# Softmax normalisation of an attention block: per-token transposes and PSUM reads replaced by a trip of sums and reciprocals through DRAM

## The chip, the core and the metric

One core of a Trainium2 chip runs one program. The metric is the device time of one execution in microseconds (us). Engine names in the profile: PE is TensorE's matrix multiply and PEld its weight load, DVE is VectorE, ACT is ScalarE, POOL is GpSimd, SP is SyncE. SP computes nothing here; it issues DMA transfers in program order.

## The reference

The input x has 32 batches of 512 tokens with 256 channels. After a layer norm xn, the output is x + attention(xn) + experts(xn). The part that the change touches is the attention:

```
att = einsum('bhqd,bhkd->bhqk', q, k) / sqrt(16) + alibi and causal bias   # 16 heads of 16 channels
att = softmax(att)
y   = einsum('bhqk,bhkd->bhqd', att, v) -> [tokens, 256]
attention = y @ w_proj.T
```

The experts are a top-2 mixture of 8 experts with a fixed capacity per batch. They run in a later phase which the change leaves alone.

## The kernel before

Three phases follow each other: attention_phase (all 32 batches, up to about 1549 us), routing_phase, expert_phase. Only the first is touched. It is a software pipeline: one **turn** per batch, written by hand for each engine. A turn has 24 **points** (k = 0 to 23), three for each of the 8 pairs of heads. At each point PE computes a piece of the scores of the current batch i (scores, L890) and a piece of the products from which DVE takes row maxima for a pair four ahead, which from k = 12 on belongs to batch i+1 (score_maxima, L874). DVE takes the maxima (maximum, L566) and ACT the exponentials (exps, L732). These pieces share three double banks of PSUM (units) in rotation. PE's scores of point k wait for DVE's maxima of point k-2, and PE's maxima products for ACT's exponentials of point k-1, so no engine can be ahead of another by much more than one or two points.

Other work is hung on fixed points: Q and K of batch i+1 at k = 1, 3, 5, 7 (qk; ACT's high_qk, then DVE's low_qk one point later, L553), values at 9 and 11, the weighted sums of head group g (4 heads) at the points of SUMS_AT = (8, 14, 20, 2) and two points later (L909), the output projection of batch i-1 at 17 and 19 (project), transposes of x of batch i+2 at 21 and 23. The fourth head group of batch i-1 falls into the turn of batch i (k = 2 and 4).

The weighted sums land in ps_y with 32 partitions for each head: 16 rows of values and 16 equal rows of the softmax sum (the ones of v_ones), with the 512 tokens along the free axis. The way from there to the projection, for each group: ACT copies ps_y to y_sums (keep_y, L739); PE transposes it back into ps_y by four f32 transposes (turn_y, L919), so that tokens are on partitions; DVE takes a reciprocal of 16 sums in each partition (L588) and multiplies (L590, normalise, at points 13, 19 and, for groups 2 and 3, points 1 and 7 of the next turn). The next group's sums wait for y_normed. When all four groups are in y_nrm, POOL splits it into two f16 halves (split_y, L474 and L476), PE transposes each half (transpose_y, L796, k = 13 and 15), ACT and DVE copy the halves to yT (keep_yt, L697 and L598), and project uses them.

Orders that the argument follows:

- POOL's turn is place_v(i), split_y(i-1), root(i+2), split_x(i+2), in this order. root is the inverse square root of the layer norm of batch i+2: 16 small instructions (L448 to L455), each waiting for the one before. It starts from DVE's guess at k = 10 (L525).
- DVE's scale_x(i+2) (L534) runs behind the maxima of points 14 to 17. Its first call waits for the whole of root(i+2).
- SP's turn is stack_qk(i,3), load_x, load_res, load_share, store_q(i+1,0), rows_c(i,1), store_k(i+1,0), stack_qk(i+1,0), store_q(i+1,1), rows_c(i,2), store_k(i+1,1), stack_qk(i+1,1), rows_c(i,3), stack_qk(i+1,2), store_acc, rows_c(i+1,0), store_xhl. A wait of one holds all that follow. stack_qk waits until the stores of Q and K have landed (qk_stored) and, at the nop of L72, until the scores that use the old stack are done.

```
def turn(i, first=False, norm=True, front=True):      # POOL
    place_v(i)
    if not first:
        split_y(i - 1)
    if norm:
        root(i + 2)
        split_x(i + 2)
```

The turns are 0 (first), 1 to 29 in a loop, 30 (without the layer norm part) and 31 (without the part for batch i+1); then comes the tail for batch 31.

Of the kernel before, what the change touches and what calls it, by code (L numbers as in the profile page):

```python
# [26 lines left out]
P = 128  # L27
T, C = 512, 256
NT = T // P
# [56 lines left out]
def attention_phase(nc, top, x, waT, wpT, wr, w1, w2, c_mask, c_krows, c_ident, c_ident32, c_maskT, xhl_dram, acc_dram,  # L86
                    qk_dram, logits, scales):
# [6 lines left out]
    with ExitStack() as ctx:  # L94
# [22 lines left out]
        ident32 = sb("ident32", [P, P], F32)  # L117
# [20 lines left out]
        y_sums = sb("y_sums", [P, T], F32)  # L138
        y_rec = sb("y_rec", [P, NT, HPG], F32)
        y_nrm = sb("y_nrm", [P, NT, C], F32)  # L140
        y_hl = sb("y_hl", [P, 2, NT, C], F16)
# [20 lines left out]
        with nc.Block() as block:  # L162
            @block.sync
            def _(sp):
                sp.dma_start(xin[:], x_v[0]).then_inc(x_landed, 16)
                for dst, src in ((wa32[:], waT.rearrange("(c p) n -> p c n", p=P)),
                                 (wp32[:], wpT.rearrange("(c p) n -> p c n", p=P)),
                                 (wr32[:], wr.rearrange("(c p) n -> p c n", p=P)),
                                 (mask_q[:], c_mask), (ident[:], c_ident), (ident32[:], c_ident32),
# [11 lines left out]
                sp.wait_ge(s_w, 7 * 16)  # L181

            @block.vector
            def _(dve):
                dve.memset(q_row[:], 0.0)
                dve.memset(scales[:, M_1:M_2 + 1], 0.0)
                dve.wait_ge(s_w, 7 * 16)
# [91 lines left out]
        y_turned = sem("y_turned")  # L279
        y_rec_made = sem("y_rec_made")  # L280
        y_normed = sem("y_normed")
        y_split = sem("y_split")
        yt_ready = sem("yt_ready")
        yt_hi = sem("yt_hi")
        yt_lo = sem("yt_lo")
# [13 lines left out]
        Y_TURNED_AT = (13, 15)  # L299
# [31 lines left out]
        with nc.Block() as block:  # L331
            @block.sync
            def _(sp):
# [61 lines left out]
                def turn(i, first=False, norm=True, front=True):  # L395
# [23 lines left out]
                    if front:  # L419
                        rows_c(i + 1, 0)  # L420
                    if norm:
# [11 lines left out]
                run_turns(sp, turn)  # L433
                load_res(NB - 1)
                store_acc(NB - 1)
# [4 lines left out]
            def _(pool):  # L440
# [60 lines left out]
            def _(dve):  # L501
# [81 lines left out]
                def normalise(b, g):  # L583
# [1109 lines left out]
```

## Time and profile before

| | |
|---|---|
| Median of 3 runs | 2892.72 us (2889.48 to 2893.07) |
| The profiled execution | 2888.79 us |
| Its span in the trace | 2887.0 us |
| Busy share of the span | PE 88%, PEld 52%, DVE 70%, ACT 57%, POOL 21% |
| Mean granted clock of TensorE | 0.967 |
| DMA | 328.97 MB, mean 114 GB/s |

The span is what the trace covers, the execution's own time is 1.8 us more. Engine shares over the whole span mix phases with different limits, so the argument uses windows of the trace.

### The profile page before, as it was taken

The numbers are of one execution on the slowest core, as the hardware profiler recorded it, in microseconds if no ns is written. First come the engines' busy times: TensorE is split into PE (matmuls) and PEld (weight loads), VectorE is DVE, ScalarE is ACT, GpSimd is POOL, SyncE is SP. The second block draws the span as 40 slices with busy tenths as digits, with TensorE's granted clock in tenths as the row PEclk, the third lists the DMA queues.
The fourth block names the chain that finished last, engine by engine and source line by source line (L and its number), as shares of the span: only waits on it lengthen the run. The fifth ranks groups of instructions, "written<-read, shape, count | busy, mean of one in ns | idle before, by whom it ended". The sixth has DMA issues, their size and how long they took to land. (4 is left out here: it accounts for less than half of the span.)

```text
span 2887.0 us, 75344 instructions
## 1 busy us (share of the span) xinstructions
PE 2554.9 (88%) x25476; PEld 1504.8 (52%) x25476; DVE 2008.7 (70%) x6471; ACT 1652.2 (57%) x2455; POOL 601.0 (21%) x935
## 2 busy tenths in 40 slices
PE   2799999999999999999983299999999999999992
PEld 1354544545444444444541166666666666666661
DVE  3899999999999999999995833444444444444432
ACT  1566666666666666666664355555555555555550
POOL 2122221222222222222210000312121212222224
PEclk9899999999999999999996699999999999999996
DMA  2334344343433434344334511333333333333324
GB/s 89 104 115 142 112 140 133 113 144 106 146 122 122 139 111 146 113 134 135 115 99 155 161 44 48 109 104 107 99 110 95 109 101 107 107 106 106 100 77 133
DMA packets 255465, 328.97 MB, mean 114 GB/s; under 512 B 35098, under 2 KB 211786, under 8 KB 255178
## 3 DMA queue, kind: packets, MB, share of 16 engines
q1 hardware_dynamic: 243028, 293.43, 31.5%
q0 software_dynamic: 12288, 33.57, 4.0%
q8 instruction: 92, 1.51, 0.2%
q14 instruction: 57, 0.47, 0.1%
HBM read 204.15 MB, written 121.63 MB: 113 GB/s over the span
## 5 line engine op out<-in xcount | busy, mean ns | idle before, releaser
L566 DVE CUSTOM_DVE_ANT_0 units<-units,mask_q 128x384 f32<-128x384 f32 (+3 forms) x2048 | 950.9, 519 | 43.0 <-PE units L874 37.1
L732 ACT ACTIVATE probs<-units,scales 128x1024 f32<-128x1024 f32 (+1 forms) x768 | 741.9, 967 | 273.5 <-PE units L895 271.5
L1561 PE MATMUL ps_o<-w2s,hs 128*128 128x256 f16 (+1 forms) x4608 | 646.8, 275 | 4.2 <-DVE yo L1461 4.2
L1410 ACT ACTIVATE relu<-ps_h,b1s,scales 128x320 f32<-128x320 f32 x512 | 316.2, 618 | 463.6 <-PE ps_h L1548 452.6
L1452 DVE TENSOR_TENSOR hs<-relu,hs 128x640 f16<-128x640 f32 x256 | 211.2, 825 | 478.9 <-ACT hs L1410 478.9
L1561 PEld LDWEIGHTS ps_o<-w2s,hs 128*128 128x128 f16 (+1 forms) x4608 | 425.9, 101 | 176.3 <-issue 107.3
L1548 PE MATMUL ps_h<-xb,w1s 128*128 128x320 f16 x3072 | 505.3, 301 | 1.1 <-DVE xb L1435 0.7
L1370 POOL DMA_INDIRECT yg<-y_scratch,rows_q x256 | 261.3, 1021 | 1060.7 <-DMA y_scratch<-yo 542.9
L1548 PEld LDWEIGHTS ps_h<-xb,w1s 128*128 128x128 f16 x3072 | 268.8, 98 | 166.7 <-issue 77.9
L909 PE MATMUL ps_y<-probs,v_ones 128*32 128x512 f32 (+3 forms) x4096 | 330.9, 441 | 6.3 <-DVE y_nrm L590 6.3
L1410 ACT ACTIVATE hs<-ps_h,b1s,scales 128x320 f16<-128x320 f32 x512 | 312.0, 609 | 0.0
L890 PE MATMUL units<-q_st,k_st 53*128 53x512 f16 (+3 forms) x2048 | 296.0, 304 | 7.0 <-DMA q_st<-c_rows 4.1
L874 PE MATMUL units<-k_st,q_st 51*128 51x384 f16 (+3 forms) x2048 | 270.9, 302 | 33.9 <-ACT probs L732 20.2
L566 DVE DVE_READ_ACCUMULATOR2_ANT maxima<- 128x1 f32 x2048 | 290.9, 142 | 0.0
L895 PE MATMUL units<-maskT 64*128 64x64 bf16 (+1 forms) x4096 | 229.6, 202 | 0.0
L781 PE MATMUL ps_m<-xT,wa 128*128 128x512 f16 x768 | 192.6, 388 | 32.8 <-DVE xT L541 26.2
L895 PEld LDWEIGHTS units<-maskT 64*128 64x128 bf16 x4096 | 190.0, 96 | 50.4 <-issue 0.7
L1531 PE MATMUL ps_x<-place,xg 128*128 128x320 f16 x1024 | 164.0, 303 | 53.5 <-DMA xg<-xhl_scratch 48.5
L890 PEld LDWEIGHTS units<-q_st,k_st 53*128 53x128 f16 x2048 | 98.5, 93 | 188.3 <-issue 141.6
L909 PEld LDWEIGHTS ps_y<-probs,v_ones 128*32 128x32 f32 x4096 | 110.0, 109 | 157.6 <-issue 127.7
L1474 DVE SCALAR_TENSOR_TENSOR spare<-yg,weight,spare 128x256 f32<-128x256 f32 x256 | 106.9, 480 | 104.6 <-DMA spare<-acc_scratch 78.4
L705 ACT ACTIVATE qk_rows<-ps_m,scales 128x512 f16<-128x512 f32 x128 | 87.9, 687 | 122.8 <-PE ps_m L781 118.2
(137 smaller groups left out, 2427.0 us busy)
## 6 DMA issues: line engine op xcount, KB each, us to landing
qk_scratch<-qk_rows SPq DMA_DIRECT2D x128, 256.0 KB, 2.3
xg<-xhl_scratch SPq DMA_DIRECT2D x64, 512.0 KB, 3.9
q_st<-qk_scratch SPq DMA_DIRECT2D x256, 96.0 KB, 2.2
k_st<-qk_scratch SPq DMA_DIRECT2D x256, 96.0 KB, 2.2
xin<-x SPq DMA_DIRECT2D x32, 512.0 KB, 4.1
xhl_scratch<-xhl SPq DMA_DIRECT2D x32, 512.0 KB, 2.6
qk_scratch<-qk_rows SPq DMA_DIRECT2D x128, 128.0 KB, 2.0
w_share<-w SPq DMA_DIRECT2D x64, 256.0 KB, 5.0
```

Source lines behind the costliest of these rows:

```text
L566: last = dve.tensor_tensor_reduce(out=tile, in0=tile, in1=mask_q[:, T - n:T], scale=1.0, scalar=-3e38, op0=ALU.add, op1=ALU.max, accum_out ...
L732: act.activation(probs[:, g % 2, 2 * jj:2 * jj + 2, r * T:r * T + size], units[:, S_SLOT[r], :, 0:size], ACT.Exp, scale=sc(S_INV)).then_in ...
L781: last = pe.matmul(out, left(l, c), right(r, c), start=(n == 0), stop=(n == len(terms) - 1), skip_group_check=True)
L874: last = pe.matmul(units[:, M_SLOT[r], s, at:at + n], q_st[rows, pr, qt * P:n], k_st[rows, pr, 0:n], start=True, stop=True, skip_group_che ...
L890: pe.matmul(units[:, S_SLOT[r], s, at:at + size], k_st[rows, pr, kt * P:(kt + 1) * P], q_st[rows, pr, kt * P:T], start=True, stop=False, s ...
L895: last = pe.matmul(units[:, S_SLOT[r], s, at:at + n], maskT[rows, 1, half], maskT[rows, 0, half, 0:n], start=False, stop=(half == 1), skip ...
L909: last = pe.matmul(ps_y[32 * j:32 * j + 32, kt * P:T], v_ones[:, kt, g * HPG + j, :], probs[:, g % 2, j, P_OFF[kt]:P_OFF[kt] + T - kt * P] ...
L1370: pool.indirect_dma_start(yg[:, k, j], None, y_dram[odd], bass.IndirectOffsetOnAxis(ap=rows_q[:, k, bb, j:j + 1], axis=0)).then_inc(yg_lan ...
L1410: last = act.activation(dst, ps_h[:, k % H_BANKS, 0:GS], ACT.Relu, bias=b1s[:, e, m:m + 1], scale=sc(UP_SC))
L1452: dve.tensor_tensor(hs[:, half, 1, at:at + 2], relu[:, at:at + 2], hs[:, half, 0, at:at + 2], ALU.subtract).then_inc(h_lo, 1)
L1548: last = pe.matmul(ps_h[:, k % H_BANKS, 0:GS], w1s[:, l, c, e, at:at + P], xb[:, r, c, e].rearrange("p b s -> p (b s)"), start=(n == 0), s ...
L1561: last = pe.matmul(ps_o[0:hi - lo, t, 0:C], hs[:, half, l, k, lo:hi], w2s[:, r, half * MH + k, e], start=(half == 0 and k == 0 and n == 0) ...
```

## The change

The weighted sums stay as they come, with channels on partitions. ACT copies ps_y of each group to one of two buffers y_sums, and SP stores it to a DRAM scratch y_raw. When the four groups of a batch have landed, SP loads the 16 rows of sums spread over 128 partitions (64 values in each) and the value rows into y_cols [128, 2, 512]. DVE takes one reciprocal at k = 9, SP stores it to rec_scratch, and loads it back with each head's row repeated on its 16 partitions (y_recs). DVE multiplies once at k = 12, POOL splits straight into yT, and project at k = 17 follows. The f32 and f16 transposes of y, keep_yt on both engines and three of each four small normalise calls are gone. PE's weighted sums now wait for y_kept and no longer for y_normed.

```diff
@@ SP
+                def store_y(b, g):
+                    sp.wait_ge(y_kept, 4 * b + g + 1)
+                    sp.dma_start(y_raw[b, g], y_sums[:, g % 2]).then_inc(y_stored[g % 2], 16)
+
+                def load_y(b):
+
+                    for n in range(2):
+                        sp.wait_ge(y_stored[n], 32 * (b + 1))
+                    apart(sp)
+                    if not first_batch(b):
+                        sp.wait_ge(y_rec_made, b)
+                    parts = y_raw[b].rearrange("g (j s d) t -> s d (g j) t", j=HPG, s=2)
+                    sp.dma_start(sums[:], parts[1, 0].rearrange("h (e t) -> h e t", e=P // NH)).then_inc(sums_in, 16)
+                    if not first_batch(b):
+                        sp.wait_ge(y_split, 2 * b)
+                    apart(sp)
+                    for c in range(NC):
+                        values = y_raw[b, 2 * c:2 * c + 2].rearrange("g (j s d) t -> s (g j) d t", j=HPG, s=2)[0]
+                        sp.dma_start(y_cols[:, c], values).then_inc(y_in, 16)
+
+                def store_rec(b):
+                    sp.wait_ge(y_rec_made, b + 1)
+                    sp.dma_start(rec_dram[b].rearrange("h (e t) -> (h e) t", e=P // NH), y_rec[:]).then_inc(rec_stored, 16)
+
+                def load_rec(b):
+                    sp.wait_ge(rec_stored, 16 * (b + 1))
+                    if not first_batch(b):
+                        sp.wait_ge(y_normed, b)
+                    apart(sp)
+                    for c in range(NC):
+                        heads = rec_dram[b, HALF * c:HALF * c + HALF].rearrange("(h o) t -> h o t", o=1)
+                        sp.dma_start(y_recs[:, c], heads.to_broadcast([HALF, HD, T])).then_inc(recs_in, 16)
...
                     if front:
                         store_k(i + 1, 0)
                         stack_qk(i + 1, 0)
+                    if not first:
+                        store_y(i - 1, 3)
+                    if front:
                         store_q(i + 1, 1)
+                    if not first:
+                        load_y(i - 1)
                     rows_c(i, 2)
                     if front:
                         store_k(i + 1, 1)
+                    if not first:
+                        store_rec(i - 1)
+                    if front:
                         stack_qk(i + 1, 1)
+                    if not first:
+                        load_rec(i - 1)
+                    store_y(i, 0)
                     rows_c(i, 3)
+                    store_y(i, 1)
                     if front:
                         stack_qk(i + 1, 2)
                     if not first:
                         store_acc(i - 1)
                     if front:
                         rows_c(i + 1, 0)
+                    store_y(i, 2)
                     if norm:
                         store_xhl(i + 2)
@@ POOL
                 def split_y(b):
                     if not first_batch(b):
-                        pool.wait_ge(yt_ready, 2 * b)
-                    pool.wait_ge(y_normed, 4 * b + 4)
+                        pool.wait_ge(p_ready, 2 * b)
+                    pool.wait_ge(y_normed, b + 1)
                     apart(pool)
-                    pool.tensor_copy(y_hl[:, 0], y_nrm[:]).then_inc(y_split, 1)
+                    pool.tensor_copy(yT[:, 0], y_cols[:]).then_inc(y_split, 1)
                     pool.wait_ge(y_split, 2 * b + 1)
-                    pool.tensor_tensor(y_hl[:, 1], y_nrm[:], y_hl[:, 0], ALU.subtract).then_inc(y_split, 1)
+                    pool.tensor_tensor(yT[:, 1], y_cols[:], yT[:, 0], ALU.subtract).then_inc(y_split, 1)
@@ DVE
+                def reciprocals(b):
+                    dve.wait_ge(sums_in, 16 * (b + 1))
+                    if not first_batch(b):
+                        dve.wait_ge(rec_stored, 16 * b)
+                    dve.reciprocal(y_rec[:], sums[:]).then_inc(y_rec_made, 1)
+
+                def normalise(b):
+                    dve.wait_ge(y_in, 16 * NC * (b + 1))
+                    dve.wait_ge(recs_in, 16 * NC * (b + 1))
+                    apart(dve)
+                    dve.scalar_tensor_tensor(y_cols[:], y_cols[:], sc(Y_SC), y_recs[:], ALU.mult, ALU.mult).then_inc(y_normed, 1)
...
                     if not first:
-                        if k == 1:
-                            normalise(i - 1, 2)
-                        if k == 7:
-                            normalise(i - 1, 3)
-                        if k - 1 == Y_TURNED_AT[1]:
-                            keep_yt(i - 1)
+                        if k == 9:
+                            reciprocals(i - 1)
+                        if k == 12:
+                            normalise(i - 1)
                         if k - 1 in PROJECT_AT:
                             add_input(i - 1, PROJECT_AT.index(k - 1))
-                    if k in (13, 19):
-                        normalise(i, (13, 19).index(k))
@@ ACT
                 def keep_y(b, g):
                     act.wait_ge(pv_ready, 4 * b + g + 1)
-                    if g or not first_batch(b):
-                        act.wait_ge(y_turned, 4 * b + g)
-                    act.activation(y_sums[:], ps_y[:], ACT.Copy).then_inc(y_kept, 1)
+                    if g >= 2 or not first_batch(b):
+                        act.wait_ge(y_stored[g % 2], 16 * (2 * b + g // 2))
+                    act.activation(y_sums[:, g % 2], ps_y[:], ACT.Copy).then_inc(y_kept, 1)
@@ PE, weighted_sums
                         if g >= 1 or not first_batch(b):
-                            pe.wait_ge(y_normed, 4 * b + g)
+                            pe.wait_ge(y_kept, 4 * b + g)
```

Removed besides: turn_y and transpose_y on PE, keep_yt on ACT and DVE, the 128x128 f32 identity and its load. The tail after turn 31 runs keep_y(31,3), store_y, load_y, reciprocals, store_rec, load_rec, normalise, split_y and the two projections one after the other. POOL's order, DVE's scale_x and all points of Q, K, values and projection stay where they are.

## Rows read from the trace of the kernel before

**Rows 1.** Busy time of each engine in a window of the attention phase

```profile
...
core 0: us, PE busy (x) PEld busy (x) DVE busy (x) ACT busy (x) POOL busy (x), PEclk, DMA share, GB/s
400.00:800.00 400.00, 373.29 (x4619) 195.95 (x4613) 380.37 (x1505) 270.64 (x353) 91.62 (x187) 1.00 0.39 129
...
```

**Rows 2.** SyncE's instructions at L336: one per pass of the loop, with first and last start

```profile
...
L336 SPq MOVE xin<-x x29: 29/29/29, 133.8 to 1406.8; - x29
...
```

**Rows 3.** Groups of instructions, 400 to 1000 us: shape, count, busy us, mean ns, idle before

```profile
...
L919 PE MATMUL ps_y<-ident,y_sums 128*128 128x128 f32 x212 | 34.8, 286 | 0.0
...
L796 PE MATMUL ps_m<-ident,y_hl 128*128 128x128 f16 x208 | 16.1, 220 | 0.0
...
L598 DVE COPY yT<-ps_m 128x1024 f16<-128x1024 f16 x13 | 8.9, 686 | 0.0
...
```

**Rows 4.** Timeline of VectorE in one turn: start, duration, line, operation

```profile
...
592.55 0.75 DVE L553 SCALAR_TENSOR_TENSOR qk_rows<-ps_m,scales,qk_rows 128x512 f16<-128x512 f32 x1
...
603.17 0.24 DVE L588 RECIPROCAL y_rec<-ps_y 128x16 f32<-128x16 f32 x1
...
603.85 0.42 DVE L566 CUSTOM_DVE_ANT_0 units<-units,mask_q 128x256 f32<-128x256 f32 x1
...
606.57 0.57 DVE L566 CUSTOM_DVE_ANT_0 units<-units,mask_q 128x384 f32<-128x384 f32 x1
...
612.76 0.57 DVE L566 CUSTOM_DVE_ANT_0 units<-units,mask_q 128x384 f32<-128x384 f32 x1
...
616.96 0.41 DVE L534 TENSOR_SCALAR xs<-xin,mv,rstd 128x256 f32<-128x256 f32 x1
617.71 0.57 DVE L566 CUSTOM_DVE_ANT_0 units<-units,mask_q 128x384 f32<-128x384 f32 x1 [0.34 <-PE units L874]
...
```

**Rows 5.** Timeline of SyncE's DMA issues in the same turn

```profile
...
600.24 0.89 SPq L366 DMA_DIRECT2D q_st<-qk_scratch  x2
...
604.11 2.73 SPq L375 DMA_DIRECT2D q_st<-c_rows  x4
...
607.66 0.39 SPq L353 DMA_DIRECT2D qk_scratch<-qk_rows  x1
609.77 0.88 SPq L366 DMA_DIRECT2D q_st<-qk_scratch  x2
610.83 0.82 SPq L366 DMA_DIRECT2D k_st<-qk_scratch  x2
...
```

**Rows 6.** Transfers: the page's issues with landing times

```profile
...
qk_scratch<-qk_rows SPq DMA_DIRECT2D x128, 256.0 KB, 2.3
...
w_share<-w SPq DMA_DIRECT2D x64, 256.0 KB, 5.0
...
```

**Rows 7.** Landing of the 512 KB reads of acc_scratch issued at L1317

```profile
...
DMA to landing us min/median/max: 3.1/3.3/4.4
...
```

**Rows 8.** Single VectorE instructions of the routing phase, at L1187 and L1141

```profile
...
L1187 DVE SCALAR_TENSOR_TENSOR spare<-t x1: 1217/1217/1217, 1598.0 to 1598.0; 128x1024 f32<-128x1024 f32 x1
...
L1141 DVE RECIPROCAL one<-one x1: 953/953/953, 1560.4 to 1560.4; 128x128 f32<-128x128 f32 x1
...
```

**Rows 9.** Timeline of GpSimd in the turn of rows 4

```profile
...
604.06 1.04 POOL L474 CAST y_hl<-y_nrm 128x1024 f16<-128x1024 f32 x1 [5.22 <-DVE y_nrm L590]
605.18 2.14 POOL L476 TENSOR_TENSOR y_hl<-y_nrm,y_hl 128x1024 f16<-128x1024 f32 x1
610.93 0.20 POOL L448 TENSOR_TENSOR rstd<-rstd 128x4 f32<-128x4 f32 x1 [3.61 <-DVE rstd L525]
...
615.40 0.20 POOL L455 TENSOR_TENSOR rstd<-rstd 128x4 f32<-128x4 f32 x1
...
```

**Rows 10.** Timeline at the end of the attention phase: ScalarE, then VectorE

```profile
...
1534.10 0.60 ACT L739 ACTIVATE y_sums<-ps_y 128x512 f32<-128x512 f32 x1 [3.51 <-PE ps_y L909]
...
1546.79 0.75 DVE L607 SCALAR_TENSOR_TENSOR acc<-ps_m,scales,x_res 128x512 f32<-128x512 f32 x1 [1.58 <-PE ps_m L781]
...
```

**Rows 11.** A 2 us window in the last turns, for the granted clock (columns as rows 1)

```profile
...
1497.00:1499.00 2.00, 1.96 (x13) 0.63 (x17) 1.96 (x7) 0.83 (x2) 0.00 (x0) 0.50 0.93 348
...
```

More of the change, by code:

```diff
@@ L137, in attention_phase @@
         probs = sb("probs", [P, 2, HPG, P_LEN], F32)
[L138 to L141, printed above, removed]
+        y_sums = sb("y_sums", [P, 2, T], F32)
+        y_cols = sb("y_cols", [P, NC, T], F32)
+        sums = sb("sums", [P, NH * T // P], F32)
+        y_rec = sb("y_rec", [P, NH * T // P], F32)
+        y_recs = sb("y_recs", [P, NC, T], F32)
         yT = sb("yT", [P, 2, NC, T], F16)
@@ L278, in attention_phase @@
         y_kept = sem("y_kept")
-        y_turned = sem("y_turned")
+        y_stored = [sem(f"y_stored{n}") for n in range(2)]
+        y_in = sem("y_in")
+        sums_in = sem("sums_in")
         y_rec_made = sem("y_rec_made")
+        rec_stored = sem("rec_stored")
+        recs_in = sem("recs_in")
         y_normed = sem("y_normed")
         y_split = sem("y_split")
-        yt_ready = sem("yt_ready")
-        yt_hi = sem("yt_hi")
-        yt_lo = sem("yt_lo")
         xr_landed = sem("xr_landed")
@@ L433, in _ @@
                 run_turns(sp, turn)
+                store_y(NB - 1, 3)
+                load_y(NB - 1)
                 load_res(NB - 1)
+                store_rec(NB - 1)
+                load_rec(NB - 1)
                 store_acc(NB - 1)
@@ L681, in _ @@
                 run_turns(dve, turn)
-                normalise(NB - 1, 2)
-                normalise(NB - 1, 3)
-                keep_yt(NB - 1)
+                reciprocals(NB - 1)
+                normalise(NB - 1)
                 add_input(NB - 1, 0)
@@ L693, in keep_xt @@
                                    ).then_inc(xt_hi, 1)
-                def keep_yt(b):
-                    act.wait_ge(yt_ready, 2 * b + 1)
-                    act.activation(yT[:, 0], ps_m[:].bitcast(F16).rearrange("p (c t) -> p c t", c=NC), ACT.Copy
-                                   ).then_inc(yt_hi, 1)
                 def high_qk(b, n):
@@ L750, in evacuate @@
                             keep_y(i - 1, 3)
-                        if k - 1 == Y_TURNED_AT[0]:
-                            keep_yt(i - 1)
                     if norm and k - 1 == X_TURNED_AT[0]:
@@ L772, in _ @@
                 keep_y(NB - 1, 3)
-                keep_yt(NB - 1)
             @block.tensor
@@ L913, in weighted_sums @@
                         last.then_inc(pv_ready, 1)
-                def turn_y(b, g):
-                    pe.wait_ge(y_kept, 4 * b + g + 1)
-                    for j in range(NT):
-                        last = pe.transpose(ps_y[:, j * P:(j + 1) * P], y_sums[:, j * P:(j + 1) * P], ident32[:])
-                    last.then_inc(y_turned, 1)
                 def piece(i, k, first, norm, front):
@@ L940, in piece @@
                             weighted_sums(b, g, (k - SUMS_AT[g]) // 2)
-                        over = SUMS_AT[g] + 4
-                        if over < POINTS and k == over and not (late and first):
-                            turn_y(b, g)
-                        if over >= POINTS and k == over - POINTS and not first:
-                            turn_y(i - 1, g)
                 def turn(i, first=False, norm=True, front=True):
@@ L989, in _ @@
                 run_turns(pe, turn)
-                turn_y(NB - 1, 2)
                 for part in range(2):
                     weighted_sums(NB - 1, 3, part)
-                turn_y(NB - 1, 3)
-                for part in range(2):
-                    transpose_y(NB - 1, part, False)
                 for n in range(2):
-                    project(NB - 1, n)
+                    project(NB - 1, n, False)
 def routing_phase(nc, top, w1, b1T, w2, b2, c_tri, c_erank, c_erow, c_brow, logits, scales, pos_slot, weight, row_of,
@@ L1598, in program @@
     qk_dram = nc.dram_tensor("qk_scratch", [NB, 2, 2, 3, P, T], F16, kind="Internal").ap()
+    y_raw = nc.dram_tensor("y_raw", [NB, NG, P, T], F32, kind="Internal").ap()
+    rec_dram = nc.dram_tensor("rec_scratch", [NB, NH, T], F32, kind="Internal").ap()
     y_dram = [nc.dram_tensor(f"y_scratch{n}", [E * GS, C], F32, kind="Internal").ap() for n in range(2)]
```

57 lines of the change are left out of this document (15 added, 42 removed).

## The prediction

> **What bounds the kernel now.** I read the page's slices first: VectorE's digits stay at the top until the end of the attention, the only phase that the change touches, and fall to about half behind it. A window of this phase says how tight it is: VectorE is busy 380.4 of 400 us, PE's matmuls 373.3, ACT 270.6, POOL 91.6 [rows 1]. The loop issues one load of x per turn, 29 of them from 133.8 to 1406.8 us, so a turn takes 1273.0 / 28 = 45.46 us [rows 2]. VectorE has about 2 us of idle time in each, in crumbs such as 0.34 us at k = 15 [rows 4]. So VectorE sets the turn; any time that it stands still for over a few tenths is lost, as PE can run at most two points ahead. What decides is therefore where VectorE will wait, and for that I read its timeline beside SP's and POOL's in one turn [rows 4, 5, 9].
>
> **What goes.** VectorE: four small normalise calls, each 0.68 us from start to start of the next instruction (603.17 to 603.85) [rows 4], 2.72 us, and keep_yt, 0.69 us with an overlap of 0.08, so 0.60 [rows 3]. Together 3.3 us a turn. PE: 16 f32 and 16 f16 transposes, whose durations overlap; the rows' busy time is 34.8 + 16.1 us in 13.2 turns, 3.9 us a turn [rows 3]. It gives nothing by itself while VectorE is the bound. ACT loses a copy of about 1 us, also under cover of VectorE.
>
> **What comes on VectorE.** One reciprocal of 64 values in each partition. There is no row of that length: 16 values take 0.24 us [rows 4], 128 take 0.95 [rows 8]; in proportion 0.24 + 48 x 0.71 / 112 = 0.55 us (bounds 0.24 and 0.95). One multiplication of 128x1024 f32 with two inputs in SBUF: the same shape and instruction takes 1.22 us at L1187 [rows 8]. Net work on VectorE: -3.3 + 0.55 + 1.22 = -1.5 us a turn. Were that all, the change would win.
>
> **First wait: SP's chain up to the reciprocals.** I replay SP's order on the times of the shown turn. stack_qk(i+1,0) starts at 600.24 and, like the later one (609.77 to 611.65), takes 1.9 us, to 602.1 [rows 5]. New behind it: store_y(i-1,3) at 602.3; its y_kept came before, as ACT copies at k = 5. A 256 KB store takes 2.1 us to be awaited (607.66 to 609.77 [rows 5]; 2.3 is the median of its kind [rows 6]), so 604.4; the two stores of store_q fit in between. load_y then issues the sums (604.5, landed about 606.7) and two value loads, until 606.0 at some 0.5 us each. rows_c(i,2), before at 604.11, starts at 606.2, its 2.7 us of issue and store_k follow as before (3.55 us from 604.11 to 607.66), so the last store of K goes at 609.7 instead of 607.66; store_rec at 610.3. stack_qk(i+1,1) must see K landed, 611.8, and issues until 613.8. Only then comes load_rec: two issues of 256 KB at 613.9 and 614.4.
>
> How long these take no row shows exactly. 2.1 us for a store of the size is the low end, 5.0 us for w_share, which queues behind 1 MB, the high one [rows 6]; a read of 512 KB from a DRAM scratch takes 3.3 us [rows 7], and it is nearest: same direction, same total. From 613.9 that gives 617.2, and I take 617.0.
>
> VectorE would reach its multiplication (before the maxima of k = 12, 612.76 [rows 4]) at 612.76 - 0.68 + 0.55 = 612.6. It waits **4.4 us**, of which 0.8 are already spent at k = 9 (606.57 - 0.68 = 605.9 [rows 4] against the sums at 606.7). Bounds: 4.4 - 1 with faster landing of everything, 4.4 + 2 with 5 us for the reads. Behind the waiting instruction queue all maxima from k = 12 on.
>
> The Trainium skill, "DMA: Bandwidth & Descriptors", Anatomy of one DMA, puts a transfer at about 2.0 us plus its bytes over 436 GB/s, a fit for the software path. By it the 256 KB stores would be 2.6 us where the rows show 2.1 to 2.3, and the 512 KB read 3.2 where rows 7 have 3.3; the waits would change by some tenths only. The rows are used.
>
> **Second wait: POOL's order.** Now y is split at k = 5 to 6, long before root: POOL's split is 604.06 to 607.32, root waits for VectorE's guess and runs 610.93 to 615.60 [rows 9], and VectorE needs it at 616.96 [rows 4], 1.3 us of slack. After the change split_y cannot start before the multiplication ends, 617.0 + 1.2 = 618.2, and root stands behind it on POOL although its input is ready. Split 0.1 + 3.3, root 4.7, hand-over 0.1: root is done at 626.4. VectorE has after 618.2 only the maxima of k = 12 to 14, 616.96 - 612.76 = 4.2 less the removed normalise of k = 13, 3.5 us, and stands before scale_x at 621.7. It waits **4.7 us**. These are durations seen in every turn, so the uncertainty is small (4.2 to 5.0). This wait is there whatever the DMAs do, as it is counted from the end of the multiplication; only a multiplication well before k = 12 would avoid it. Meanwhile PE works up to point 16 and stops.
>
> **The turn.** -3.3 + 1.8 + 4.4 + 4.7 = +7.5 us, less the crumb at k = 15 (0.34 [rows 4]), when PE is ahead: +7.15. The 29 loop turns: +207 us. Turn 0 has no y of an earlier batch: 0. Turn 30 has no root: 4.4 - 1.5 and some idle absorbed, +2. Turn 31 has few maxima: +1.
>
> **The tail.** Before, from ACT's last copy at 1534.10 to the end of the last add, 1547.54 [rows 10]. PE's last sums no longer wait for normalise, so the copy comes about 1 us earlier and ends at 1533.7. Then nothing hides the round trips: store 2.2, sums 2.3, reciprocal 0.55, store 2.2, two loads 3.1, multiplication 1.3, split 3.4, two projections and adds some 5.3 (an estimate out of the old tail's 13.4 us, which held the same work): 1554.1. +7 us, bounds +4 and +10.
>
> **Costed at nothing.** SP's other new stores (0.4 us of issue each; its queue idles while it waits for stack_qk and acc); 2.1 MB more of DMA traffic a turn, 46 GB/s beside 129 on a DMA share of 0.39 [rows 1], so about 0.53 afterwards; the double buffer of y_sums. rows_c(i,2) comes 2.1 us later and lands at about 610.9 against PE's use at k = 12; that just fits, and behind a waiting VectorE it costs nothing. Without that cover it would cost up to 1 us.
>
> **Sum.** 207 + 2 + 1 + 7 = +217 on the profiled execution's 2888.8, 3106; the median of the runs is 3.9 us above that execution, so **3110 us**.
>
> **Rivals.**
> - *Faster.* The waits are hidden because SP and DMA run ahead and VectorE simply loses 1.5 us of work: 30 x -1.5 + 7 = -38, 2855 us. The Trainium skill, "Perfetto Trace Analysis", Identifying the Most-Contended Engine, says that the engine with the highest occupancy is the one to relieve, and by that rule this change gains. For it: VectorE's 95% share. Against it: root behind split_y, which no DMA speed removes. It decides if the multiplication could end before about 613, 4 us earlier than replayed. Chance 0.06.
> - *Only POOL's wait.* SP's chain is shorter than replayed, the reciprocals arrive by k = 12: -1.5 + 4.7 - 0.3 = +2.9, times 29, + 8: 2985 us. Chance 0.11.
> - *PE's clock falls.* PE now stops for some 2 us twice a turn. After idles of 0.4 to 1.4 us near 1496 us the granted clock was 0.50 in 1497 to 1499 us, with PE busy 1.96 of the 2 us [rows 11]. If each stop brings 2 us at 1.2 GHz, PE does a microsecond less, and half of this reaches VectorE: up to +2 us a turn, 3170 us. Slow landing of the reads gives about the same. Chance 0.13.
> - *No change*: the waits happen to equal the gain. 0.01.
>
> **How the numbers follow.** The forecast, both waits, has 0.69; its own range is 3040 to 3165. The range from 2980 to 3190 takes in the rival with one wait and most of the clock's. Something of 0.2% (about 6 us) can be told from no change; faster 0.06, same 0.01, slower 0.93.
>
> **What would show it.** Turns of about 52.6 us in place of 45.5; VectorE idle about 4 us ahead of the multiplication, released by y_recs, and 4.7 us ahead of scale_x, released by POOL's last root step, which starts right behind split_y; POOL's split near k = 12; stack_qk's issue just before load_rec. VectorE's share in the loop about 80%. Wrong if scale_x never waits, if load_rec is issued long before k = 12, or if PE and not VectorE is what the others wait for.

## The result, and the profile after

The changed kernel takes **3270.3 us** (median of 4 runs, 3264.7 to 3274.1) against 2891.4 us before (4 runs on the same chip): ratio **1.131**, 95% interval 1.129 to 1.133. It is slower, as forecast, but by 379 us and not by 217: outside the range. The profiled execution's span is 3262.9 us against 2887.0, 375.9 more.

The same window as [rows 1], and the load of x, one per pass of the loop, as in [rows 2]:

```profile
core 0: us, PE busy (x) PEld busy (x) DVE busy (x) ACT busy (x) POOL busy (x), PEclk, DMA share, GB/s
400.00:800.00 400.00, 287.78 (x3431) 140.81 (x3423) 293.13 (x1135) 208.69 (x271) 70.17 (x142) 0.88 0.42 139
```

```profile
...
L336 SPq MOVE xin<-x x29: 29/29/29, 132.9 to 1743.4; - x29
...
```

A turn takes (1743.4 - 132.9) / 28 = 57.5 us, before 45.46. VectorE is busy 73% of the window instead of 95%: now nothing in it is at its limit. The clock granted to PE is 0.88 instead of 1.00, and the DMA share has hardly risen, as the extra bytes are spread over longer turns. What VectorE and PE wait for, from 500 to 1000 us (8.7 turns; us in total, times, longest). The first line is VectorE's largest wait before the change, in the same window (11 turns); the rest is after it:

```profile
DVE units L566 <- PE units L874: 6.1, 22, 0.3
```

```profile
engine line waited for: us in total, times, longest us
DVE y_cols L643 <- DMA y_recs<-rec_scratch: 61.6, 9, 7.6
DVE xs L584 <- POOL rstd L505: 33.2, 9, 3.7
DVE units L616 <- PE units L897: 17.3, 34, 0.9
DVE y_rec L637 <- DMA sums<-y_raw: 9.7, 8, 1.4
...
```

```profile
engine line waited for: us in total, times, longest us
PE units L904 <- DVE maxima L616: 82.1, 9, 10.0
...
PE units L913 <- DMA q_st<-c_rows: 8.9, 10, 1.4
...
```

The two waits that the prediction named are there: 6.8 us (61.6 / 9) ahead of the multiplication, 3.7 us ahead of scale_x. One turn, VectorE first (against [rows 4]), then SP (against [rows 5]), then POOL (against [rows 9]):

```profile
start us, us, engine line op out<-in xcount [idle before <-releaser]
...
726.16 0.55 DVE L637 RECIPROCAL y_rec<-sums 128x64 f32<-128x64 f32 x1 [1.22 <-DMA sums<-y_raw]
...
739.45 1.28 DVE L643 SCALAR_TENSOR_TENSOR y_cols<-y_cols,scales,y_recs 128x1024 f32<-128x1024 f32 x1 [6.91 <-DMA y_recs<-rec_scratch]
...
743.77 0.70 DVE L616 CUSTOM_DVE_ANT_0 units<-units,mask_q 128x512 f32<-128x512 f32 x1 [0.73 <-PE units L897]
...
748.86 0.41 DVE L584 TENSOR_SCALAR xs<-xin,mv,rstd 128x256 f32<-128x256 f32 x1 [3.68 <-POOL rstd L505]
...
```

```profile
...
723.78 0.65 SPq L390 DMA_DIRECT2D sums<-y_raw  x1
724.66 1.47 SPq L396 DMA_DIRECT2D y_cols<-y_raw  x2
726.25 2.78 SPq L375 DMA_DIRECT2D q_st<-c_rows  x4
...
730.41 0.33 SPq L400 DMA_DIRECT2D rec_scratch<-y_rec  x1
731.22 0.90 SPq L366 DMA_DIRECT2D q_st<-qk_scratch  x2
732.30 0.82 SPq L366 DMA_DIRECT2D k_st<-qk_scratch  x2
733.36 1.56 SPq L409 DMA_DIRECT2D y_recs<-rec_scratch  x2
735.18 0.38 SPq L380 DMA_DIRECT2D y_raw<-y_sums  x1
...
```

```profile
...
740.85 1.04 POOL L524 CAST yT<-y_cols 128x1024 f16<-128x1024 f32 x1 [23.10 <-DVE y_cols L643]
741.97 2.12 POOL L526 TENSOR_TENSOR yT<-y_cols,yT 128x1024 f16<-128x1024 f32 x1
744.05 0.20 POOL L498 TENSOR_TENSOR rstd<-rstd 128x4 f32<-128x4 f32 x1
...
748.53 0.20 POOL L505 TENSOR_TENSOR rstd<-rstd 128x4 f32<-128x4 f32 x1
```

Read from top to bottom this is the chain that the prediction replayed: the sums are issued behind store_q, the store of the reciprocals (730.41) behind K's stores, the loads of y_recs (733.36) behind stack_qk; the multiplication starts 6.1 us after the first issue; POOL's split and then root follow it; VectorE gets root's end at 748.73. PE meanwhile, and the granted clock with the DMA engines' share:

```profile
...
742.42 0.28 PE L904 MATMUL units<-ident,c_hl 128*32 128x128 f16 x1 [9.37 <-DVE maxima L616]
...
743.55 3.21 PE L932 MATMUL ps_y<-probs,v_ones 128*32 128x512 f32 x16
...
```

```profile
core 0: us, PE busy (x) PEld busy (x) DVE busy (x) ACT busy (x) POOL busy (x), PEclk, DMA share, GB/s
736.00:737.00 1.00, 0.00 (x0) 0.00 (x0) 0.00 (x0) 0.00 (x0) 0.00 (x0) 0.50 0.92 281
737.00:738.00 1.00, 0.00 (x0) 0.00 (x0) 0.00 (x0) 0.00 (x0) 0.00 (x0) 0.50 0.46 168
738.00:739.00 1.00, 0.00 (x0) 0.00 (x0) 0.00 (x0) 0.00 (x0) 0.00 (x0) 0.50 0.41 156
739.00:740.00 1.00, 0.00 (x0) 0.00 (x0) 0.56 (x1) 0.00 (x0) 0.00 (x0) 0.50 0.04 14
...
```

PE stops for 9.4 us and comes back at 0.50, that is 1.2 GHz; 16 weighted sums then take 3.21 us. In the window of 0.92 the store issued at 735.18 runs beside the loads. In the last two microseconds before the multiplication all engines stand and only the loads are left, and the 16 DMA engines show a share of 0.46 and 0.41, although nothing competes. The tail, against [rows 10]:

```profile
...
1902.23 0.55 DVE L637 RECIPROCAL y_rec<-sums 128x64 f32<-128x64 f32 x1 [10.87 <-DMA sums<-y_raw]
1914.02 1.28 DVE L643 SCALAR_TENSOR_TENSOR y_cols<-y_cols,scales,y_recs 128x1024 f32<-128x1024 f32 x1 [11.23 <-DMA y_recs<-rec_scratch]
...
1923.99 0.75 DVE L651 SCALAR_TENSOR_TENSOR acc<-ps_m,scales,x_res 128x512 f32<-128x512 f32 x1 [1.58 <-PE ps_m L812]
...
```

### The profile page after: what moved, and what is told of

Its sections match the earlier page's. It is cut to its first block and busy times, and to the rows that moved or that the text cites. A ratio compares the mean times of both kernels' runs of the same rounds, so it can differ in the third digit from the quotient of the medians.

```text
span 3262.9 us, 73945 instructions
## 1 busy us (share of the span) xinstructions
PE 2516.3 (77%) x24452; PEld 1434.6 (44%) x24452; DVE 1975.7 (61%) x6247; ACT 1626.1 (50%) x2423; POOL 598.7 (18%) x935
## 5 line engine op out<-in xcount | busy, mean ns | idle before, releaser
L766 ACT ACTIVATE probs<-units,scales 128x1024 f32<-128x1024 f32 (+1 forms) x768 | 731.1, 967 | 376.5 <-PE units L918 374.4
L913 PE MATMUL units<-q_st,k_st 53*128 53x512 f16 (+3 forms) x2048 | 306.6, 314 | 114.0 <-DVE maxima L616 82.2
L932 PE MATMUL ps_y<-probs,v_ones 128*32 128x512 f32 (+3 forms) x4096 | 375.1, 488 | 1.8 <-ACT probs L766 1.8
L897 PE MATMUL units<-k_st,q_st 51*128 51x384 f16 (+3 forms) x2048 | 282.3, 313 | 82.5 <-ACT probs L766 74.0
L904 PE MATMUL units<-ident,c_hl 128*32 128x128 f16 x128 | 30.9, 242 | 287.1 <-DVE maxima L616 281.1
L918 PE MATMUL units<-maskT 64*128 64x64 bf16 (+1 forms) x4096 | 237.1, 207 | 0.0
L755 ACT ACTIVATE c_rows<-units 32x128 f16<-32x128 f16 x128 | 33.5, 262 | 343.7 <-PE units L918 327.2
```

The costliest lines, as they stand in the source:

```text
L766: act.activation(probs[:, g % 2, 2 * jj:2 * jj + 2, r * T:r * T + size], units[:, S_SLOT[r], :, 0:size], ACT.Exp, scale=sc(S_INV)).then_in ...
L897: last = pe.matmul(units[:, M_SLOT[r], s, at:at + n], q_st[rows, pr, qt * P:n], k_st[rows, pr, 0:n], start=True, stop=True, skip_group_che ...
L913: pe.matmul(units[:, S_SLOT[r], s, at:at + size], k_st[rows, pr, kt * P:(kt + 1) * P], q_st[rows, pr, kt * P:T], start=True, stop=False, s ...
L918: last = pe.matmul(units[:, S_SLOT[r], s, at:at + n], maskT[rows, 1, half], maskT[rows, 0, half, 0:n], start=False, stop=(half == 1), skip ...
L932: last = pe.matmul(ps_y[32 * j:32 * j + 32, kt * P:T], v_ones[:, kt, g * HPG + j, :], probs[:, g % 2, j, P_OFF[kt]:P_OFF[kt] + T - kt * P] ...
```

## The experiments

All times are medians; ratios are to the kernel before on the same chip. Waits per turn are the total of the window 500 to 1000 us over the times.

**1. Root ahead of the split on POOL.**

```diff
                     place_v(i)
-                    if not first:
-                        split_y(i - 1)
                     if norm:
                         root(i + 2)
+                    if not first:
+                        split_y(i - 1)
+                    if norm:
                         split_x(i + 2)
```

> POOL's order is root, split_y, split_x instead of split_y, root, split_x; nothing else. Theory (two waits of VectorE, one after the other): the 3.7 us wait ahead of scale_x goes, the 6.9 us wait ahead of the multiplication stays; 29 turns x 3.7 to 4.4 us = 107 to 128 us less than the changed kernel's 3270, so 3142 to 3163. Rival (after the first wait PE runs at the lower clock and is the bound, POOL's wait only lies in its shadow): under 40 us less, over 3230.

3218.7 us, ratio 1.112 (1.110 to 1.114): 52 us less, a miss between the theory's 107 and the rival's 40. The wait of scale_x is gone altogether, so it was POOL's order. But only half of its 107 us came back: VectorE's waits for PE's units rose from 17.3 to 37.3 us in the window. POOL's wait had covered PE, which comes back late and slow from its stop (experiment 6 tests the slowness).

**2. y_recs as plain rows.** Both loads fetch 128 distinct rows of y_raw; the division by the softmax sums is left out (the multiplication takes the smaller of the scaled value and y_recs).

```diff
-  heads = rec_dram[b, HALF * c:HALF * c + HALF].rearrange("(h o) t -> h o t", o=1)
-  sp.dma_start(y_recs[:, c], heads.to_broadcast([HALF, HD, T]))
+  sp.dma_start(y_recs[:, c], y_raw[b, c])
```

> The two loads of y_recs are plain reads of 128 rows of 2 KB each from y_raw, same bytes, without the repetition and with an outer dimension of 128 in place of 8; the multiplication takes another scale and a minimum in place of the product, so the softmax division is left out. Theory (a transfer whose outermost dimension is 8 runs on 8 of the 16 DMA engines): the loads land about 2.6 us after the second issue instead of 5.2; the first wait falls by 2.5 us or more, 29 x 2.5 to 3.5 = 73 to 100 us less, 3170 to 3197. Rival (the loads are late because of the transfers queued around them): within 20 us of 3270. Does not tell the number of engines from the repetition of rows; e4 does.

3200.1 us (1.106): 70 us less, just short of the 73 expected. Same bytes, same place in the queue, and the wait falls from 6.8 to 4.6 us:

```profile
...
DVE y_cols L642 <- DMA y_recs<-y_raw: 45.8, 10, 4.8
...
```

**3. No wait for y_recs.** The multiplication does not use y_recs (the division is left out); the loads still run.

```diff
-  dve.wait_ge(recs_in, 16 * NC * (b + 1))
-  dve.scalar_tensor_tensor(y_cols[:], y_cols[:], sc(Y_SC), y_recs[:], ALU.mult, ALU.mult)
+  dve.scalar_tensor_tensor(y_cols[:], y_cols[:], sc(A_INV), y_cols[:], ALU.mult, ALU.min)
```

> The multiplication does not wait for y_recs and does not read it (y_cols with itself, another scale and a minimum: the softmax division is left out); all transfers stay. Theory: the first wait (6.9 us) goes, the wait for the sums (1.2) and POOL's wait ahead of scale_x (4.0 to 4.7) stay; 29 x 6.5 to 7.5 = 190 to 218 us less, 3050 to 3080. With it PE's clock stays up, which may add 20 us. Rival (SP and the DMA queue set the turn, not VectorE's wait): under 60 us less.

3056.5 us, ratio 1.057 (1.055 to 1.058): 214 us less, as expected, 29 turns at 7.4 us. The whole first wait is worth that much: 6.8 us the wait itself, the rest a shorter wait of PE (2.6 us at most instead of 10.0) with less behind it, which is argued. What stays, 164 us, is the second wait (3.8 us) with the sums' and the tail.

**4. The same loads with 16 outermost.** A permutation of the channels (wp is loaded to match) gives loads of y_recs with outermost dimension 16 and 8 rows under each; the y_cols loads likewise.

```diff
+  values = parts[0, 8 * c:8 * c + 8].rearrange("d h t -> h d t")
...
+  heads = rec_dram[b].rearrange("(h o) t -> h o t", o=1)
+  sp.dma_start(y_recs[:, c], heads.to_broadcast([NH, HD // NC, T]))
```

> Channels are laid on partitions as (16 heads, 8 channels) with the other 8 channels of each head in the second half, so that the loads of y_cols and of y_recs have an outermost dimension of 16 instead of 8; y_recs is still loaded in two transfers of 256 KB that read each row of reciprocals over and over; the rows of the projection weights are laid out to match. The result is the same. Theory (number of DMA engines): as e2, 73 to 100 us less than 3270, and the gain of e2 and e4 agrees within 20 us. Rival (reading the same 2 KB row 16 times is what is slow): e2 gains and e4 does not (over 3250).

3227.2 us, ratio 1.117 (1.115 to 1.119): 43 us less, a miss: 73 to 100 were expected, within 20 us of experiment 2, and it is 27 us short of that one. The wait is 5.4 us (48.2 / 9), against 4.6 with plain rows, and PE's wait for c_rows is gone (0.4 us in the window instead of 8.9). Windows of one microsecond between issue (722.83) and multiplication (727.74):

```profile
core 0: us, PE busy (x) PEld busy (x) DVE busy (x) ACT busy (x) POOL busy (x), PEclk, DMA share, GB/s
...
725.00:726.00 1.00, 0.00 (x0) 0.00 (x0) 0.00 (x0) 0.00 (x0) 0.00 (x0) 0.50 0.99 262
726.00:727.00 1.00, 0.00 (x0) 0.00 (x0) 0.00 (x0) 0.00 (x0) 0.00 (x0) 0.50 0.88 291
727.00:728.00 1.00, 0.00 (x0) 0.00 (x0) 0.26 (x1) 0.00 (x0) 0.00 (x0) 0.50 0.12 43
...
```

The share is 0.99 and 0.88 where it was 0.46 and 0.41. A store of y_raw, issued at 724.41, runs beside the loads here; what has gone is the stretch behind it in which the loads alone use half of the engines.

**5. Outermost 8, nothing repeated** (division left out as in 2).

```diff
-  sp.dma_start(y_recs[:, c], y_raw[b, c])
+  values = y_raw[b, 2 * c:2 * c + 2].rearrange("g (j s d) t -> s (g j) d t", j=HPG, s=2)[0]
+  sp.dma_start(y_recs[:, c], values)
```

> Part left out: the division by the softmax sums. Both loads of y_recs read real values out of y_raw (as the plain version with 128 distinct rows did), but in the layout of the value loads: outermost dimension 8, 16 rows under each, nothing repeated. Theory (a transfer whose outermost dimension is 8 is carried by a part of the DMA engines, repeated rows or not): y_recs lands as slowly as in the changed kernel, 5 to 6 us after its first issue instead of the 3.0 of the plain read; the wait ahead of the multiplication is about 6.5 us per turn and the time 3250 to 3275 us. Rival (it is reading the same row 16 times that is slow): lands in about 3.0 to 3.4 us as the plain read, wait about 4.6 us, 3200 to 3215 us.

3276.5 us, ratio 1.132 (1.130 to 1.135), the changed kernel's time and 1.5 us above the range expected:

```profile
...
DVE y_cols L643 <- DMA y_recs<-y_raw: 62.0, 9, 7.4
...
```

So at 8 outermost the repeated reading costs nothing. From first issue to multiplication the loads take 6.1 us in the turn shown of the changed kernel and 5.8 as the median over all its turns; with distinct rows and 8 outermost a median of 6.0; with 16 outermost (repeated) 4.9 in the turn shown, median 4.6; as plain rows a median of 3.8. Counted over the packets of the traces, 8.4 are in flight at a time while the loads are alone, in the changed kernel and here; in experiments 2 and 4 it is 16.6 to 16.8. So the loads with 8 outermost are carried by half of the 16 engines. That fits a rule of the Trainium skill, "DMA: Bandwidth & Descriptors", Why a DMA increments its semaphore by 16 and not by 1: the number of DMA engines is the largest one up to 16 that divides the slowest dimension of both sides. The share of about one half at 737 to 739 us agrees. I knew the shape of these loads from the diff and did not hold this rule against it.

It is not the whole of the first wait's excess. From 8 to 16 outermost the median falls by 1.2 us, from there to plain rows by another 0.8, although both use all engines. Experiments 2 and 4 differ in the shape of the rows, in SP's issue time (0.35 us a load against 0.60) and in repeated reading at once, and no run parts these.

**6. PE kept busy in the stop.** 30 products of 128x512 f16 on PE at k = 13, whose result is not used; the second kernel of this group is that of 1 with the same, the third that of 1 with 43.

```diff
+  if front and not first and k == 13:
+      pe.wait_ge(v_kept, 2 * (i + 1) + 2)
+      for n in range(30):
+          pe.matmul(ps_m[:], ident[:], xT[:, 0, n % 2, :], start=True, stop=True, skip_group_check=True)
```

> The changed kernel with 30 extra products of 128x512 f16 on PE at k = 13 (into ps_m, read by nobody), 6.5 us of work inside the 9 us in which PE stands still. Theory (the long stop drops PE's granted clock to half, and PE's slow restart costs VectorE about 1.4 us a turn and lengthens its way to scale_x, where POOL's wait hides it): the granted clock of the loop rises from 0.88 to above 0.95; VectorE's waits for PE's maxima products fall by about 1 us a turn; 20 to 40 us less than 3270. Rival (clock without effect): within 12 us, or slower because of the added work.

> The extra products of e5 together with POOL's order of e1. Theory (the part of POOL's wait that e1 did not give back, 107 to 128 expected and 52 measured, was taken by PE at half clock): now the full amount comes, 3270 - 52 - 29 x 2.2 = 3155, range 3140 to 3170. Rival (something else holds VectorE after k = 14): within 15 us of e1's 3219.

> As e6 with 43 extra products in place of 30: in e6 they ended 2.8 us before VectorE came back, and the clock had fallen again when PE's next piece began (16 weighted sums in 3.21 us instead of 1.71). 43 x 0.22 = 9.5 us fill the whole stop. Theory (half clock after the stop is what holds VectorE after k = 14 once POOL's wait is gone): the sums take 1.7 us, VectorE's wait for PE's products falls by 1 to 2 us a turn, 29 to 58 us less than e1's 3219 and under e6's 3203. Rival (clock without effect): within 15 us of 3203, or slower.

Alone: 3303.7 us, ratio 1.142, **33 us more**, a miss: the clock in the loop rose from 0.88 to 0.94 only, since it fell again elsewhere (0.70 over 704 to 712 us), and scale_x's wait grew from 3.7 to 4.1 us, which makes 12 of the 33; the rest stays open. VectorE's wait at the units fell by 0.3 us a turn only (14.7 us in the window instead of 17.3). With root first: 30 products 3203.3 us (1.106), 15 us less than experiment 1 and a miss against 3140 to 3170, as they ended 2.8 us before VectorE came back and the 16 sums still took 3.21 us; 43 products **3171.6 us** (1.097, 1.095 to 1.099), 47 us less than experiment 1, as expected. Only there the clock stays up: 1.00 in the window 400 to 800 us against 0.89 in experiment 1 and 0.97 with 30 products, and the 16 sums take 1.71 us. So PE's falling clock costs some 1.6 us a turn once POOL's wait does not hide it; useless products bring it back.

**7. SP's order.** The loads of y_recs go ahead of stack_qk(i+1,1), and the value loads from before rows_c to behind the store of the reciprocals.

```diff
-                    load_y(i - 1)
+                    load_sums(i - 1)
                     rows_c(i, 2)
...
                     store_rec(i - 1)
+                    load_y(i - 1)
+                    load_rec(i - 1)
                     stack_qk(i + 1, 1)
-                    load_rec(i - 1)
```

> Only SP's order changes: the sums are loaded before rows_c(i,2) as now, but the two value loads come after store_rec, and load_rec goes ahead of stack_qk(i+1,1). Theory (SP's chain sets the first wait): load_rec is issued about 3 us earlier, the wait ahead of the multiplication falls from 6.8 to about 3.7, PE's wait for c_rows goes; 29 x 3 = 87 us less, 3170 to 3195. Rival (the transfer time itself, moved as a whole with its traffic, is what counts): under 30 us less.

3260.4 us, ratio 1.127 (1.125 to 1.129): 10 us less, a miss. The loads are issued 2.3 us earlier (11.9 us behind the first issue of stack_qk(i+1,0) instead of 14.2), but directly behind the two value loads, which have the same narrow shape. While only these four are in flight, from 733 to 736 us, the DMA share is 0.52 to 0.56, so both pairs use the same half of the engines. The loads are used 7.4 us after issue instead of 5.8 (medians), and the wait is still 6.2 us: most of what was gained in the queue was lost in the transfer.

**8. All together, and later points.** Root first, SP's order of 7, the layout of 4 with one 256 KB load of y_recs (read with stride 0 by the multiplication), reciprocals at k = 10, multiplication at k = 14.

```diff
-  if k == 9:   reciprocals(i - 1)
+  if k == 10:  reciprocals(i - 1)
-  if k == 12:  normalise(i - 1)
+  if k == 14:  normalise(i - 1)
```

> All together: POOL's order of e1, SP's order of e7, the layout of e4 with one load of 256 KB for the reciprocals of both halves (read twice by a broadcast), reciprocals at k = 10, multiplication at k = 14. Same result as the reference. Theory (the change's own work is less on VectorE, only its waits cost): no wait of VectorE over 0.5 us is left, the turn is 45.5 - 1.5 = 44 us, tail +8: 2891 - 45 + 8 = 2854, range 2835 to 2875. Rival (DMA traffic and PE's coupling leave at least 1.5 us of waits a turn): 2885 or more.

3013.4 us, ratio 1.042 (1.041 to 1.044). Far better, and 160 us above what was expected; the rival's bound, 2885 or more, holds. A term unknown until then: scale_x's first call.

```profile
...
702.54 1.04 POOL L528 CAST yT<-y_cols 128x1024 f16<-128x1024 f32 x1 [1.78 <-DVE y_cols L648]
703.59 2.35 DVE L589 TENSOR_SCALAR xs<-xin,mv,rstd 128x256 f32<-128x256 f32 x1
703.66 2.13 POOL L530 TENSOR_TENSOR yT<-y_cols,yT 128x1024 f16<-128x1024 f32 x1
707.35 0.40 DVE L589 TENSOR_SCALAR xs<-xin,mv,rstd 128x256 f32<-128x256 f32 x1
...
```

It ends 0.15 us behind POOL's subtraction. So do all 29 calls that overlap one in this trace, at 2.34 to 2.37 us each, and no other call takes more than 0.5. The next kernel moves only scale_x by one point, from k = 14 to 17 to 15 to 18:

```diff
-  if k in (14, 15, 16, 17):
+  if k in (15, 16, 17, 18):
```

> e8 with scale_x behind the maxima of k = 15 to 18 instead of 14 to 17, nothing else. In e8 the first call of scale_x took 2.35 us instead of 0.41 wherever it began while POOL's subtraction of split_y ran, and ended with it. Theory (VectorE's tensor_scalar stands still while POOL runs its 128x1024 instruction): the first call is 0.41 to 1.0 us, 29 x 1.4 to 1.9 = 40 to 55 us less than 3013. Rival (PE or the transfers hold the turn): within 15 us.

**2946.4 us**, ratio 1.019 (1.018 to 1.021), 67 us less, more than the 40 to 55 expected; the longest call of the line goes from 2365 to 841 ns. Where the first call now begins 1.46 us into the subtraction (18 turns) it takes 0.82 to 0.84 us and again ends 0.15 us behind it. This is the best version found; the turn is 46.5 us, VectorE busy 365.0 of 400 us. Two more on top of it: the reciprocals stored ahead of K's second store, and with that 3 unused products each at k = 13 and 15.

```diff
                     rows_c(i, 2)
+                    store_rec(i - 1)
                     store_k(i + 1, 1)
-                    store_rec(i - 1)
```

> e10 with store_rec ahead of store_k(i+1,1) on SP. Theory: the reciprocals are stored and loaded 1 us earlier, the wait ahead of the multiplication (1.2 us in e8) falls to 0.2; 29 us less than e10. Rival: store_k and stack_qk come later by as much and give it back: within 10 us of e10.

> e11 with three extra products of 128x512 on PE at k = 13 and at k = 15, about as long as each of the removed f16 transposes (0.6 us). Theory (with its transposes gone PE stops for 1 to 1.5 us near k = 14, its clock falls and PE is late for VectorE; the old transposes kept it up): the granted clock rises above e11's and the time falls by 10 to 40 us. Rival (only added work): same or slower than e11.

2951.7 us (1.021, 1.019 to 1.023) and 2946.3 us (1.019, 1.018 to 1.021): no gain from the first, where 29 us were expected, and the clock, at 1.00 now, brings 5 us, which the intervals do not tell from nothing.

**9. The last wait ahead of the multiplication.** From the best version, 1.2 us a turn were left there. Three kernels with the multiplication at k = 15 and scale_x at 16 to 19:

```diff
-  PROJECT_AT = (17, 19)
-  X_TURNED_AT = (21, 23)
+  PROJECT_AT = (18, 20)      # then (19, 21), then (18, 19)
+  X_TURNED_AT = (22, 23)
```

> From the tuned version with scale_x at k = 15 to 18 (2946 us, 1.2 us of wait per turn left ahead of the multiplication, 1.9 us at the units): multiplication at k = 15, scale_x at 16 to 19, projection at 18 and 20, turns of x at 22 and 23. Theory (only waits keep VectorE's 1.5 us less of work from paying): the multiplication's wait of 1.2 us goes, turn 45.0 to 45.5, 2895 to 2920 us, within 1.5% of the kernel before. Rival (what is pushed back crowds the end of the turn: xT, K and values for the next point are late and PE stops, so that the wait only moves): 2935 to 2990 us.

> The version with the multiplication at k = 15 and scale_x at 16 to 19, but with the projections at k = 19 and 21 instead of 18 and 20. Theory (2976 us came from projection and weighted sums falling on one point, k = 20, which took PE 4.8 us in a row at half clock and left VectorE 2.5 us idle): the unit wait falls by about 2 us per turn, turn 44.9 to 45.7, 2890 to 2920 us, best so far. Below 2885 would say that the removed VectorE work pays after all. Rival (PE as a whole is late at the end of the turn): 2940 to 2975 us.

> As the kernel with projections at 19 and 21, but at k = 18 and 19. Theory (only the coincidence with the weighted sums at k = 20 costs): as that one within 20 us, 2890 to 2935 us; the projection at k = 18 comes 3 points behind the multiplication, some 5 us, and POOL's split needs 3.4, so it is ready. Rival (points 18 and 19 are crowded with scale_x on VectorE and two projections on PE): 2940 us or more.

2976.0 (1.029), 3012.9 (1.042) and 2982.0 us (1.031). In all three the wait for y_recs is gone, and in all three the time is worse, where 2890 to 2935 had been expected. With the projections at 18 and 20 one falls on the point of weighted sums:

```profile
...
744.47 0.23 PE L910 MATMUL units<-ident,c_hl 128*32 128x128 f16 x1 [1.78 <-DVE maxima L621]
...
745.32 2.66 PE L818 MATMUL ps_m<-wp,yT 128*128 128x256 f16 x12
747.91 2.15 PE L938 MATMUL ps_y<-probs,v_ones 128*32 128x512 f32 x16
...
```

PE spends 4.7 us on it, part of it at half clock, and VectorE waits up to 2.5 us at the units. I took this coincidence for the cause; taking it away did not help. At 19 and 21 the wait at the units is as long (35.6 us in the window against 36.0), PE waits 18.7 us for c_rows (0.9 with 18 and 20), and VectorE stands 2.0 us for ACT's part of Q; at 18 and 19 the second projection waits for the add of the first (21.1 us in the window, PE for ACC at L657). Each position that cures one wait makes another. Whether some arrangement of all points would beat the kernel before stays open; none tried did.

## Why the prediction was wrong in size

By its own steps, per turn, forecast against measured:

| step | forecast | measured |
|---|---|---|
| work taken from and put on VectorE | -1.5 | -1.1 (busy time of a turn by the windows: 43.23 before, 42.15 after; the new instructions took 0.55 and 1.28, forecast 0.55 and 1.22) |
| wait for the sums at k = 9 | 0.8 | 1.2 |
| wait for y_recs | 3.6 | **6.8** |
| wait of scale_x for root | 4.7 | 3.7 |
| more waits at the units | not in the sum | 1.4 (17.3 / 8.7 turns = 2.0, before 6.1 us in 500 us = 0.55) |
| crumb | -0.34 | not separated |
| turn | +7.15 | **+12.05** (the terms above make 12.0) |

The forecast's own terms add up to 7.26 and not 7.15; that slip is 3 us in all.

- **What bounds it: right.** VectorE set the turn; its stalls became the turn's growth, almost one to one. Experiment 3 gave back the first wait whole.
- **First wait: the chain right, its last link wrong. This is the step that failed.** "How long these take no row shows exactly": I took the 3.3 us of a 512 KB read [rows 7], nearest in direction and bytes. But that read is not of this shape. From first issue to use it was 6.1 us in the turn shown, 5.8 as the median, instead of 3.1. Of these 2.7 us, 1.2 are the half of the DMA engines that a load with 8 outermost leaves idle (experiments 4 and 5), 0.8 lie between 16 outermost and plain rows (experiments 2 and 4) and are not explained further, and 0.7 stay even with plain rows. The upper end that I named, 5 us, was still too low. The replay up to the issue was good: from the first issue of stack_qk(i+1,0) it comes 14.2 us later, against 13.7 in the replay. 3.2 us times 29 turns is 93 us of the 160 missed; the waits at the units make 41, the last turns and the tail 23, and the other terms nearly cancel.
- **Second wait: right, and a little less.** 3.7 for 4.7 us, as VectorE had lost 0.73 us at the units between. Experiment 1 took it away by the order on POOL alone.
- **PE's clock: named as a rival; it did fall, and its price here is not shown.** The rival had PE stopping 2 us twice; it stopped 9.4 us in one. What it may have cost in this kernel lies in the 1.4 us a turn at the units, some 40 us, but how much of that is the clock is not shown: the products alone took 0.3 us a turn off these waits and made the kernel slower. That the clock is behind such waits experiment 6 shows only for the order with root first (47 us).
- **Costed at nothing: c_rows.** "That just fits": PE waited 0.9 us for it, ten times in the window, and this waiting was gone with wider loads (4). What it cost VectorE was not separated.
- **The last turns and the tail.** Turns 29 to 31 grew by 26.6 us, forecast 10; from the end of the last copy to the last add 26.9 us (1897.86 to 1924.74) instead of 12.8, +14 where +7 was forecast, with the store of the reciprocals 6.0 us in coming back and the loads 5.2. The store was issued behind 1 MB of loads; that this held it is argued only.
- **The faster rival and its rule.** The Trainium skill, "Perfetto Trace Analysis", Identifying the Most-Contended Engine, says to optimize the engine with the highest occupancy first. That is VectorE at 95%, and the change takes about 1.1 us of work a turn off it. No version gained from it: the best has VectorE less busy (91% of a turn that is 1.0 us longer) and is 1.9% slower. In this kernel relieving that engine did not pay: the work that went was smaller than the waits that its replacement hung on the same engine.

## What to carry to other kernels

When a change hangs a DRAM round trip on the engine that sets the pace, replay the queue that issues it, and price each transfer by its shape, not only by its bytes: in this case loads with 8 outermost ran on half of the DMA engines. A stall of the bound engine pays three times: for itself, for the in-order neighbour whose ready work now stands behind it (root), and, once nothing else hides it, for PE's clock. Before relieving a busy engine of 2 to 3% of its work, ask whether every instruction put in has its input ready well ahead of its place in the order.

## What the runs showed of the hardware

- **Loads with 8 outermost ran at a DMA share of about one half** (0.46 and 0.41, and 0.52 to 0.56 with four of them in flight) and took 5.8 to 6.0 us to use (medians); the same bytes with 16 outermost took 4.6, plain rows 3.8. SP also needs longer to issue them: 0.66 us each against 0.35 for plain rows.
- **A small VectorE instruction stood still beside POOL.** tensor_scalar on 128x256 f32 from SBUF to SBUF took 2.35 us instead of 0.41 and ended within 0.2 us of POOL's 2.13 us subtraction, in 29 turns of 29; moved by a point, the kernel gained 67 us. The Trainium skill, "SBUF — State Buffer", SBUF: two separate sides, has VectorE and GpSimd share a port pair that whichever starts first holds for its whole instruction. The row agrees that one stood for the length of the other's; by the recorded starts VectorE's was 0.07 us ahead, and it was VectorE that stood.
- **A stop of PE costs beyond its end.** After 9.4 us of standing the granted clock was still 0.50 up to 746 us, 3.6 us after PE's return, and 0.69 in the next 2 us; over the loop it was 0.88 instead of 1.00, although PE had less to do.
